# A two-layer transformer and RWKV kernel on one core: the order of the queues in the second layer's pipeline is rewritten

## The chip, the core and the metric

The kernel runs on one core of a Trainium2 chip. A core has five engines, each with a queue of its own that it works through strictly in order: TensorE (PE; loads of weights are shown as PEld), VectorE (DVE), ScalarE (ACT), GpSimd (POOL) and SyncE (SP), which here only issues DMAs. They meet through semaphores: an instruction may wait for a count that another engine raises. The metric is the device time of one launch in microseconds (us). All data are float32.

## The reference

Two blocks follow each other on x of shape (8, 256, 512). The first is a decoder layer: LayerNorm, self-attention, cross-attention to a context, and a feed-forward with a tanh-approximated GELU. The second is an RWKV-6 block, cut here to what matters:

```python
# first block, its end
ln_out = layernorm(x, ln3_s, ln3_b)
x = x + gelu(ln_out @ w1 + b1) @ w2 + b2
# second block
xa = _ln(x, ln1_w, ln1_b)
sx = concatenate([state[:, 1:2] - xa[:, :1], xa[:, :-1] - xa[:, 1:]], axis=1)
xxx = tanh((xa + sx * maa_x) @ maa_w1).reshape(b, l, 5, DM)
xxx = einsum('blfd,fde->blfe', xxx, maa_w2)
xm = xa[:, :, None] + sx[:, :, None] * (maa_stack + xxx)
xk, xw, xv, xr, xg = (xm[:, :, j] for j in range(5))
w = exp(-exp(time_decay + tanh(xw @ td_w1) @ td_w2))
r, k, v, g = xr @ Wr.T, xk @ Wk.T, xv @ Wv.T, silu(xg @ Wg.T)
def step(s, rkvw):                      # scanned over the 256 positions
    a = k_t[..., :, None] * v_t[..., None, :]
    out = einsum('bhi,bhij->bhj', r_t, u * a + s)
    return a + w_t[..., :, None] * s, out
x1 = x + groupnorm(out) * g @ Wo.T
xc = _ln(x1, ln2_w, ln2_b)
sx2 = concatenate([state[:, 0:1] - xc[:, :1], xc[:, :-1] - xc[:, 1:]], axis=1)
rr = sigmoid((xc + sx2 * ffn_maa_r) @ Wfr.T)
kk = square(relu((xc + sx2 * ffn_maa_k) @ Wfk.T))
return x1 + rr * (kk @ Wfv.T)
```

## The kernel before

`attention_block` computes both attentions for all eight sequences in the first 860 us or so and is not touched. `recurrent_block` does the rest as a software pipeline over the batch. Its six stages are the letters of `STAGES = "lfnasc"`:

- **l** loads a sequence and does the LayerNorm ahead of the feed-forward; PE turns the result (`hT3`).
- **f** is the feed-forward: `ff1(i)` for i = 0 to 7, ScalarE's `gelu(i)` on each, and `ff2(i)` for i = 0 to 7, which DVE adds to `xf` (`take_ff2`).
- **n** is the next LayerNorm (turned as `xaT`), its shift `sx` (POOL), `z` (DVE), the product `t1`, and the first two mixes.
- **a** makes the five mixes (`mix(a, f)` on PE, `shift(a, f)` on DVE, `add_xa(a, f)` on POOL), and from them k, td1/td2 (the decay), v, r, g, and `bonus`.
- **s** is the scan. DVE does it in eight steps, `step(s, u)`: a product k*v into a ring of two slots, a scan with the decay, a product with r. PE sums the rows of each step with `add_rows(s, u)`; ScalarE's `begin(s, u)` lays the start state into a slot and `take_rows` carries four steps' sums out.
- **c** is group norm (`dev`, `var`), the output product `wo`, a LayerNorm (ScalarE's `root(c, 1)`, DVE's `ln_apply`, turned as `xcT`), and the channel mix (`rr`, `kk`, `kv`).

The stages run on different sequences at the same time. In one *round* l works on sequence i, f on i-1, and so on to c on i-5. There are 13 rounds, 0 to 12: 0 to 4 fill the pipeline, 5, 6 and 7 hold all six stages (a loop of three), 8 to 12 drain it. On PE round 4 starts at 1113.4 us of the span, 5 at 1240.2, 6 at 1389.2, 7 at 1541.7, 8 at 1692.0, 9 at 1842.3, 10 at 1963.9, 11 at 2068.9 and 12 at 2158.4.

The order of work within a round is written out by hand, once for each engine, in a function `body(t)`; whoever's data is late stops its engine and all that stands behind. PE's `body` interleaves the stages, DVE's and ScalarE's follow it. Two things tie the queues together beside the data:

- PSUM banks. Stage a has three banks in rotation, c two, and l, f and n share two. A product may start only when the tile that was three (or two) places earlier in its bank has been taken. `bonus` follows g in stage a's list of tiles, so the second tile of `bonus` lies in the bank of the first tile of g, which DVE frees with its product into `gT`.
- The table sets of ScalarE: between a Gelu and a Sqrt, or a Sqrt and a Tanh, stands an `ACT_TABLE_LOAD`.

In DVE's `body`, the LayerNorm of c stands ahead of g and z:

```python
ln_apply(c, 1, xr, h2, c_links, c_std, c_h)      # waits for root(c, 1)
...
dve.wait_ge(tanh_g.sem, tanh_g.at(a, k + 1))     # gT: frees g's banks
...
dve.wait_ge(sx_made.sem, sx_made.at(n, 1))       # z, then step(s, 4)
```

## Time and profile before

| | |
|---|---|
| median of 3 runs | 2238.52 us (2238.12 to 2244.5) |
| the profiled execution | 2244.5 us, its span 2242.8 us |
| mean granted TensorE clock | 0.933 of full |
| PE busy | 1972.2 us (88%) |
| DVE busy | 1434.6 us (64%) |
| ACT busy | 859.1 us (38%) |
| POOL busy | 523.8 us (23%) |
| chain that ended last | PE 44% of the span, DVE 7%, ACT 3%, DMA 3% |

The shares are means over stages with different limits. Which engine leads in a round is read from the busy time in that round's window; where one engine stopped another, from the timeline, in which a row names its start, how long it lasted, the line, the tiles, the count of instructions, and in brackets how long the engine had been idle and who released it. Float32 matmuls are shown as two records each.

### The profile page before, as it was taken

To read this page: it belongs to the slowest core of one execution; us is meant where nothing else is said; L and a number is where in the kernel's file an instruction comes from. 1 tells how busy PE (TensorE), PEld (TensorE's weight loads), DVE (VectorE), ACT (ScalarE), POOL (GpSimd) and SP (SyncE) were. 2 spreads that over 40 slices of the span, in tenths; PEclk is the share of its full clock that TensorE was granted. 3 is DMA by queue.
4 is the path that set the end of the run, shared out by engine and by line. 5 is a ranking of instruction groups with operands and counts; after the bars stand their busy time and mean duration, and the time that the engine had idled before them with its cause. 6 is when DMAs were issued, how large, how long until landed. Compare 5 with 4: busy or idle time off the path is not lost.

```text
span 2242.8 us, 30164 instructions
## 1 busy us (share of the span) xinstructions
PE 1972.2 (88%) x11012; PEld 1352.9 (60%) x11012; DVE 1434.6 (64%) x2431; ACT 859.1 (38%) x2016; POOL 523.8 (23%) x248
## 2 busy tenths in 40 slices
PE   5789999999999854999998999999999998796455
PEld 4566676666665533667675766776767666564233
DVE  2366776666766430121388887787786878999951
ACT  2466676666665431222121422432423313231221
POOL 1233334334333230011020310302204103040100
PEclk9789999999999976999998999999999998888688
DMA  5000010000000005543545636447445454353321
GB/s 193 24 1 25 11 33 23 9 23 19 23 14 11 15 26 137 165 163 132 198 141 179 197 104 221 156 134 252 141 139 190 141 170 141 102 173 111 124 75 47
DMA packets 155185, 234.54 MB, mean 105 GB/s; under 512 B 24152, under 2 KB 72024, under 8 KB 155080
## 3 DMA queue, kind: packets, MB, share of 16 engines
q1 hardware_dynamic: 138184, 216.28, 29.3%
q10 hardware_dynamic: 16896, 16.80, 2.1%
...
## 4 chain that ended last, share of the span: by engine, by line
PE 44%; DVE 7%; ACT 3%; DMA 3%; issue 2%; SPq 2%; POOL 1%; POOLq 0%; ACTq 0%; DVEq 0%
PE b_f_bank L1511 10%; PE b_f_bank L1501 9%; PE b_a_bank L1534 8%; PE b_c_bank L1544 6%; PE b_a_bank L1553 4%; DVE b_ring L1739 3%; PE b_c_bank L1534 2%; PE b_y_bank L1573 2%; DVE b_ring L1728 1%; DMA b_o<-b_o_all 1%; PE b_c_bank L1553 1%; PE b_f_bank L1655 1%; DVE b_ring L1746 1%; POOL b_mixed L1417 1%; SPq L1348 0%
## 5 line engine op out<-in xcount | busy, mean ns | idle before, releaser
L299 POOL TENSOR_TENSOR a_prob<-a_prob,a_rowinv 128x1024 f32<-128x1024 f32 x128 | 242.4, 1894 | 511.0 <-DVE a_rowinv L657 510.9
L1739 DVE TENSOR_TENSOR_SCAN b_ring<-b_ws,b_ring 128x1028 f32<-128x1028 f32 x128 | 352.2, 2792 | 6.0 <-ACT b_ring L1951 3.1
L823 ACT ACTIVATE a_prob<-a_score,a_low 128x256 f32<-128x256 f32 x512 | 253.6, 497 | 246.7 <-DVE a_low L649 246.7
L1417 POOL TENSOR_TENSOR b_mixed<-b_mixed,b_xaT 128x1024 f32<-128x1024 f32 x40 | 120.0, 3000 | 620.9 <-DVE b_mixed L1756 620.9
L1511 PE MATMUL b_f_bank<-b_w_ring,b_f1T 128*128 128x512 f32 x512 | 240.2, 619 | 12.0 <-DMA b_w_ring<-in_w_dram 6.6
L1501 PE MATMUL b_f_bank<-b_hTf,b_w_ring 128*128 128x256 f32 x1024 | 236.4, 387 | 12.8 <-ACT b_xaT L1931 5.4
L1501 PEld LDWEIGHTS b_f_bank<-b_hTf,b_w_ring 128*128 128x128 f32 x1024 | 195.3, 193 | 48.9 <-issue 19.9
L649 DVE CUSTOM_DVE_ANT_0 a_score<-a_score,a_fill 128x256 f32<-128x256 f32 x512 | 196.6, 448 | 5.0 <-DVE a_score L636 0.2
L1788 DVE TENSOR_TENSOR b_xf<-b_f_bank,b_xf 128x512 f32<-128x512 f32 x64 | 44.0, 688 | 223.1 <-PE b_f_bank L1511 223.1
L636 DVE SCALAR_TENSOR_TENSOR a_score<-a_S,a_mask 128x1024 f32<-128x1024 f32 x128 | 150.8, 1220 | 51.9 <-PE a_S L435 51.9
L1511 PEld LDWEIGHTS b_f_bank<-b_w_ring,b_f1T 128*128 128x128 f32 x512 | 99.2, 198 | 130.8 <-issue 120.0
L1534 PE MATMUL b_a_bank<-b_mixed,b_shared 128*128 128x256 f32 x768 | 174.7, 385 | 3.1 <-POOL b_mixed L1417 3.1
L628 DVE TENSOR_SCALAR a_ctxT<-a_O,a_vec 128x256 f32<-128x256 f32 x64 | 31.0, 484 | 211.8 <-PE a_O L465 211.8
L1534 PEld LDWEIGHTS b_a_bank<-b_mixed,b_shared 128*128 128x128 f32 x768 | 148.4, 194 | 29.2 <-POOL b_mixed L1417 4.7
L449 PE MATMUL a_S<-a_ident,a_prob 128*128 128x128 f32 x1024 | 134.6, 289 | 22.6 <-DVE a_score L636 21.3
L1746 DVE TENSOR_TENSOR b_ring<-b_ring,b_rs 128x2048 f32<-128x2048 f32 x64 | 152.4, 2381 | 2.2
L1728 DVE TENSOR_TENSOR b_ring<-b_ks,b_vs 128x2048 f32<-128x2048 f32 x64 | 152.8, 2388 | 0.9 <-PE b_y_bank L1573 0.5
L449 PEld LDWEIGHTS a_S<-a_ident,a_prob 128*128 128x128 f32 x1024 | 125.5, 150 | 45.2 <-DVE a_score L636 26.3
L835 ACT ACTIVATE a_probT<-a_S 128x1024 f32<-128x1024 f32 x128 | 128.7, 1006 | 4.6 <-PE a_S L449 4.6
L1756 DVE SCALAR_TENSOR_TENSOR b_mixed<-b_a_bank,b_vec,b_sx 128x256 f32<-128x256 f32 x160 | 68.6, 478 | 90.1 <-PE b_a_bank L1553 90.1
L368 PE MATMUL a_G<-a_hT,a_w_qkv 128*128 128x256 f32 x512 | 118.4, 386 | 6.1 <-DMA a_w_qkv<-in_w_qkv_dram 5.0
L1573 PE MATMUL b_y_bank<-b_ring,b_same_quad 128*32 128x128 f32 x2048 | 74.6, 289 | 47.3 <-DVE b_ring L1746 47.2
...
## 6 DMA issues: line engine op xcount, KB each, us to landing
...
```

The costliest lines, as they stand in the source:

```text
L299: nc.gpsimd.tensor_tensor(two, two, inv.to_broadcast([P, 2 * TT, SEQ]), ALU.mult)\
L449: last = nc.tensor.transpose(S[:, j, k * SEQ + a * P:k * SEQ + (a + 1) * P], prob[:, HPG * (g % 2) + j, a * SEQ + k * P:a * SEQ + (k + 1) ...
L636: last = nc.vector.scalar_tensor_tensor(out=score[:, two, :], in0=S[:, 2 * pair:2 * pair + 2, :], scalar=-SCORE_SCALE, in1=mask[:, at:at + ...
L649: last = nc.vector.tensor_tensor_reduce(sc, sc, fill[:, at, a * SEQ:(a + 1) * SEQ], 1.0, 3.0e38, ALU.add, ALU.min, low[:, HPG * g + j, a:a ...
L823: last = nc.scalar.activation(prob[:, slot, a * SEQ:(a + 1) * SEQ], score[:, slot, a * SEQ:(a + 1) * SEQ], ACT.Exp, bias=low[:, head, a:a ...
L1417: nc.gpsimd.tensor_tensor(mixed[:, f % 2, :, :], mixed[:, f % 2, :, :], xaT[:, :, 1:SEQ + 1], ALU.add)\
L1501: last = nc.tensor.matmul(bank[:, m * SEQ:(m + 1) * SEQ], w1[:, cg, col_:col_ + P], hTf[:, cg, :], start=(cg == 0), stop=(cg == CG - 1))
L1511: last = nc.tensor.matmul(bank[:, :], f1T[:, quarter % 2, cg, at * P:(at + 1) * P], w2[:, cg, :], start=(cg == 0), stop=(cg == CG - 1))
L1534: last = nc.tensor.matmul(tile(name, k)[:, m * SEQ:(m + 1) * SEQ], w[:, c, (2 * k + m) * P:(2 * k + m + 1) * P], act[:, c, :], start=(c == ...
L1728: nc.vector.tensor_tensor(slot[:, :, :, 1:SEQ + 1], ks[:, :, :].unsqueeze(1).to_broadcast([P, JCOLS, IROWS, SEQ]), vs[:, u // 2 % 2, u % 2 ...
L1739: last = nc.vector.tensor_tensor_scan(x_, flat(ws[:, :, :]), x_, 0.0, ALU.mult, ALU.add)
L1746: nc.vector.tensor_tensor(x_, x_, rs[:, :, :].unsqueeze(1).to_broadcast([P, JCOLS, IROWS, SEQ]), ALU.mult).then_inc(weighed.sem, 1)
```

## The change

Only the order in the three `body` functions of PE, DVE and ScalarE is changed; POOL's and SP's stay. Nothing is added or taken away except table loads of ScalarE, which follow its order. On PE: `ff1(0)` goes behind k and mix 2; `add_rows` for steps 0, 1, 2, 3, 4, 5 and 7 go ahead of the feed-forward product that stood before them; mix 3 goes between `ff1(2)` and `ff1(3)`; `bonus` goes from behind `add_rows(4)` to before `xcT`. On DVE: `step(s, 7)` goes behind `take_ff2` 4 and 5. On ScalarE: `gelu(4)` goes behind `begin(5)` and `take_rows(0)`, and `root(c, 1)` behind `gelu(4)`; `root(l, 2)` goes behind `gelu(6)`, `gelu(7)` and `begin(7)`.

```diff
--- before.py
+++ after.py
@@ -1583,22 +1583,23 @@
             def body(t):
                 l, f, n, a, s, c = t.stages()
 
-                if f is not None:
-                    ff1(t, f, 0)
                 if a is not None:
                     pe.wait_ge(mix_made.sem, mix_made.at(a, 1))
                     project_T(a, "k", loaded("Wk", a), mixed[:, 0, :, :])
                     mix(a, 2)
+                if f is not None:
+                    ff1(t, f, 0)
+                if a is not None:
                     pe.wait_ge(mix_made.sem, mix_made.at(a, 2))
                     pe.wait_ge(*bank_free(a, "td1", 0))
                     for cg in range(CG):
                         last = nc.tensor.matmul(tile("td1", 0)[:, 0:SEQ], td_w1[:, cg, :], mixed[:, 1, cg, :],
                                                 start=(cg == 0), stop=(cg == CG - 1))
                     last.then_inc(full["a"].sem, 1)
+                if s is not None:
+                    add_rows(s, 0)
                 if f is not None:
                     ff1(t, f, 1)
-                if s is not None:
-                    add_rows(s, 0)
                 if a is not None:
                     pe.wait_ge(*emptied(a, "td1", 0))
                     by_group(a, "td2", lambda cg: td_w2[:, cg * P:(cg + 1) * P], lambda cg: tdt[:, :])
@@ -1613,20 +1614,22 @@
                     by_group(c, "var", lambda cg: mean_head[:, :], lambda cg: sq[:, cg, :])
                 if a is not None:
                     project_T(a, "v", W["Wv"], mixed[:, 0, :, :], (1,))
+                if s is not None:
+                    add_rows(s, 1)
+                if f is not None:
+                    ff1(t, f, 2)
+                if a is not None:
                     mix(a, 3)
-                if s is not None:
-                    add_rows(s, 1)
-                if f is not None:
-                    ff1(t, f, 2)
+                if f is not None:
                     ff1(t, f, 3)
                 if a is not None:
                     pe.wait_ge(mix_made.sem, mix_made.at(a, 4))
                     project_T(a, "r", W["Wr"], mixed[:, 1, :, :])
                     mix(a, 4)
+                if s is not None:
+                    add_rows(s, 2)
                 if f is not None:
                     ff2(t, f, 0)
-                if s is not None:
-                    add_rows(s, 2)
                 if c is not None:
                     pe.wait_ge(yg_made.sem, yg_made.at(c, 1))
                     project(c, "wo", loaded("Wo", c), o)
@@ -1638,10 +1641,13 @@
                 if n is not None:
                     pe.wait_ge(a_h.sem, a_h.at(n, 1))
                     turn(n, "xaT", xa, t)
+                if s is not None:
+                    add_rows(s, 3)
                 if f is not None:
                     ff1(t, f, 4)
-                if s is not None:
-                    add_rows(s, 3)
+                if a is not None:
+                    pe.wait_ge(rk_made.sem, rk_made.at(a, 1))
+                    by_group(a, "bonus", lambda cg: u_head[:, cg, :], lambda cg: mixed[:, 1, cg, :])
                 if c is not None:
                     pe.wait_ge(c_h.sem, c_h.at(c, 1))
                     turn(c, "xcT", sq[:, :, :].rearrange("p c t -> p (c t)").rearrange("p (a n) -> p a n", a=TT))
@@ -1656,13 +1662,10 @@
                                                     maa_w1[:, cg, m * P:(m + 1) * P], z[:, cg, :],
                                                     start=(cg == 0), stop=(cg == CG - 1))
                     last.then_inc(full_sem("t1"), 1)
+                if s is not None:
+                    add_rows(s, 4)
                 if f is not None:
                     ff2(t, f, 2)
-                if s is not None:
-                    add_rows(s, 4)
-                if a is not None:
-                    pe.wait_ge(rk_made.sem, rk_made.at(a, 1))
-                    by_group(a, "bonus", lambda cg: u_head[:, cg, :], lambda cg: mixed[:, 1, cg, :])
                 if c is not None:
                     pe.wait_ge(xr_made.sem, xr_made.at(c, 1))
                     project(c, "rr", W["Wfr"], g)
@@ -1670,11 +1673,10 @@
                     ff2(t, f, 3)
                 if c is not None:
                     project_T(c, "kk", loaded("Wfk", c), bv)
+                if s is not None:
+                    add_rows(s, 5)
                 if f is not None:
                     ff1(t, f, 6)
-                if s is not None:
-                    add_rows(s, 5)
-                if f is not None:
                     ff1(t, f, 7)
                 if c is not None:
                     pe.wait_ge(kk_made.sem, kk_made.at(c, 1))
@@ -1692,9 +1694,10 @@
                     turn(l, "hT3", xa, t)
                 if f is not None:
                     ff2(t, f, 6)
+                if s is not None:
+                    add_rows(s, 7)
+                if f is not None:
                     ff2(t, f, 7)
-                if s is not None:
-                    add_rows(s, 7)
                 if n is not None:
                     mix(n, 1)
 
@@ -1881,11 +1884,11 @@
                     if n is not None:
                         dve.wait_ge(*filled(n, "xaT", 1))
                     ln_apply(l, 2, x2, xa, l_links, l_std, l_h)
-                if s is not None:
-                    step(s, 7)
                 if f is not None:
                     take_ff2(f, 4)
                     take_ff2(f, 5)
+                if s is not None:
+                    step(s, 7)
                 if c is not None:
 
                     dve.wait_ge(*emptied(c, "rr", 1))
@@ -2048,8 +2051,6 @@
                     take(a, "r", rT, r_dram)
                 if s is not None:
                     begin(s, 4)
-                if c is not None:
-                    root(c, 1, c_var, c_std)
                 if a is not None:
                     for k in range(2):
                         act.wait_ge(*filled(a, "g", k))
@@ -2059,12 +2060,13 @@
                             .then_inc(tanh_g.sem, 1)
                 if n is not None:
                     take_ln(n, "xaT", xaT, "m_ln1_w", "m_ln1_b", 1)
-                if f is not None:
-                    gelu(f, 4)
                 if s is not None:
                     begin(s, 5)
                     take_rows(s, 0)
-                if c is not None:
+                if f is not None:
+                    gelu(f, 4)
+                if c is not None:
+                    root(c, 1, c_var, c_std)
                     take_ln(c, "xcT", xcT, "m_ln2_w", "m_ln2_b", 0)
                 if f is not None:
                     gelu(f, 5)
@@ -2085,14 +2087,13 @@
                             .then_inc(empty_sem("kk"), 1)
                     act.wait_ge(*emptied(c, "kk", 1))
                     nc.scalar.activation(sq[:, :, :], sq[:, :, :], ACT.Square).then_inc(kk_made.sem, 1)
+                if f is not None:
+                    gelu(f, 6)
+                    gelu(f, 7)
+                if s is not None:
+                    begin(s, 7)
                 if l is not None:
                     root(l, 2, l_var, l_std)
-                if f is not None:
-                    gelu(f, 6)
-                    gelu(f, 7)
-                if s is not None:
-                    begin(s, 7)
-                if l is not None:
                     take_hidden(l)
                 if s is not None:
                     take_rows(s, 1)
```

PE in a full round, from the turn of xaT on (L1573 is `add_rows`, L1501 `ff1(4)`, L1553 with `b_u_head` is `bonus`, L1524 the turn to `xcT`):

```order
+L1566 REGISTER_ALU
+L1573 MATMUL b_y_bank<-b_ring,b_same_quad 32x128 x16
 L1483 ISA
 L1501 MATMUL b_f_bank<-b_hTf,b_w_ring 128x256 x8
-L1566 REGISTER_ALU
-L1573 MATMUL b_y_bank<-b_ring,b_same_quad 32x128 x16
+L1551 REGISTER_ALU
+L1553 MATMUL b_a_bank<-b_mixed,b_u_head 128x256 x2
+L1551 REGISTER_ALU
+L1553 MATMUL b_a_bank<-b_mixed,b_u_head 128x256 x2
 L1520 REGISTER_ALU
 L1524 MATMUL b_c_bank<-b_ident,b_sq 128x128 x4
```

`add_rows(3)` moved ahead of `ff1(4)`, and both tiles of `bonus` now stand in front of `xcT`.

ScalarE in a full round, before, from `begin(4)` to the tanh of g (`b_std` waiting for `b_c_var` is `root(c, 1)`):

```order
-L1951 COPY b_ring<-b_s 128x8 [waits b_y_summed]
-L1922 ACT_TABLE_LOAD
-L1922 ACTIVATE b_std<-b_meanvar,b_eps_col 128x2 [waits b_c_var]
-L2055 REGISTER_ALU
-L2057 ISA [waits b_a_full]
-L2058 ACT_TABLE_LOAD
-L2058 ACTIVATE b_gT<-b_a_bank 128x512 [waits b_g_out]
```

ScalarE in a full round now, from `begin(5)` to the first copy for `xcT`:

```order
+L1954 COPY b_ring<-b_s 128x8 [waits b_y_summed]
+L1962 ISA [waits b_y_summed]
+L1963 ACTIVATE b_osum<-b_y_bank 128x512 [waits b_o_out]
+L1968 REGISTER_ALU
+L1970 ACTIVATE b_f1T<-b_f_bank,b_b_col 128x256 [waits b_f_full_f]
+L1970 ACTIVATE b_f1T<-b_f_bank,b_b_col 128x256
+L1925 ACT_TABLE_LOAD
+L1925 ACTIVATE b_std<-b_meanvar,b_eps_col 128x2 [waits b_c_var]
+L1929 ISA
+L1929 COPY b_xcT<-b_stateT 128x4
```

The root of c went from ahead of g's tanh to behind `begin(5)`, the rows taken out (L1963) and both halves of `gelu(4)`.

DVE near the end of a full round, before (L1728 to L1746 is `step(s, 7)`, L1788 a `take_ff2`):

```order
-L1776 TENSOR_SCALAR b_xa<-b_x,b_meanvar,b_rstd 128x512 x2
-L1728 TENSOR_TENSOR b_ring<-b_ks,b_vs 128x8x256
-L1732 REGISTER_ALU
-L1739 SCALAR_TENSOR_TENSOR b_ring<-b_ws,b_ring 128x1028 x2
-L1746 TENSOR_TENSOR b_ring<-b_ring,b_rs 128x8x256
-L1786 REGISTER_ALU
-L1787 REGISTER_ALU
-L1788 TENSOR_TENSOR b_xf<-b_f_bank,b_xf 128x512
-L1786 REGISTER_ALU
-L1787 REGISTER_ALU
-L1788 TENSOR_TENSOR b_xf<-b_f_bank,b_xf 128x512
```

DVE at the same place now (L1731 to L1749 is `step(s, 7)`, L1791 a `take_ff2`):

```order
+L1779 TENSOR_SCALAR b_xa<-b_x,b_meanvar,b_rstd 128x512 x2
+L1789 REGISTER_ALU
+L1790 REGISTER_ALU
+L1791 TENSOR_TENSOR b_xf<-b_f_bank,b_xf 128x512
+L1789 REGISTER_ALU
+L1790 REGISTER_ALU
+L1791 TENSOR_TENSOR b_xf<-b_f_bank,b_xf 128x512
+L1731 TENSOR_TENSOR b_ring<-b_ks,b_vs 128x8x256
+L1735 REGISTER_ALU
+L1742 SCALAR_TENSOR_TENSOR b_ring<-b_ws,b_ring 128x1028 x2
+L1749 TENSOR_TENSOR b_ring<-b_ring,b_rs 128x8x256
```

The step moved behind both takes.

## Rows read from the trace of the kernel before

**Rows 1.** busy time by window, round 7: window, length, then PE, PEld, DVE, ACT, POOL, PEclk, DMA

```profile
1541.70:1692.00 150.30, 147.29 (x776) 102.30 (x776) 117.41 (x102) 47.79 (x85) 31.49 (x10) 0.99 0.51 171
```

**Rows 2.** timeline of PE, round 7: start us, us, engine, line, names, count [idle before]

```profile
1574.78 1.99 PE L1553 MATMUL b_a_bank<-b_t,b_maa_w 32*128 32x256 f32 x8
1576.70 1.08 PE L1573 MATMUL b_y_bank<-b_ring,b_same_quad 128*32 128x128 f32 x32
1577.71 7.17 PE L1501 MATMUL b_f_bank<-b_hTf,b_w_ring 128*128 128x256 f32 x32
1584.72 7.07 PE L1534 MATMUL b_a_bank<-b_mixed,b_Wr 128*128 128x256 f32 x32
```

**Rows 3.** timeline of POOL, round 7: the add behind shift 3

```profile
1577.83 4.09 POOL L1417 TENSOR_TENSOR b_mixed<-b_mixed,b_xaT 128x1024 f32<-128x1024 f32 x1 [8.37 <-DVE b_mixed L1756]
```

**Rows 4.** timeline of PE, round 7: g, ff1(4), xcT, ff2(2), rr

```profile
1608.69 7.07 PE L1534 MATMUL b_a_bank<-b_mixed,b_shared 128*128 128x256 f32 x32
1617.45 3.72 PE L1501 MATMUL b_f_bank<-b_hTf,b_w_ring 128*128 128x256 f32 x16 [0.82 <-ACT b_xaT L1931]
1622.12 1.10 PE L1524 MATMUL b_c_bank<-b_ident,b_sq 128*128 128x128 f32 x8
1629.96 3.60 PE L1511 MATMUL b_f_bank<-b_w_ring,b_f1T 128*128 128x512 f32 x8
1636.33 7.03 PE L1544 MATMUL b_c_bank<-b_Wfr,b_g 128*128 128x512 f32 x16
```

**Rows 5.** timeline of ScalarE: gelu(4), a sqrt table load, and root(c) in round 11

```profile
1621.21 0.84 ACT L1967 ACTIVATE b_f1T<-b_f_bank,b_b_col 128x256 f32<-128x256 f32 x2 [1.60 <-PE b_f_bank L1501]
1655.44 1.28 ACT L1922 ACT_TABLE_LOAD   x1
2115.87 0.29 ACT L1922 ACTIVATE b_std<-b_meanvar,b_eps_col 128x2 f32<-128x2 f32 x1 [9.61 <-DVE b_meanvar L1768]
```

**Rows 6.** timeline of DVE: z, step 4, g of stage c; gT; the apply

```profile
1620.38 1.68 DVE L1849 SCALAR_TENSOR_TENSOR b_z<-b_sx,b_vec,b_xaT 128x256 f32<-128x256 f32 x4 [3.27 <-POOL b_sx L1452]
1621.97 2.29 DVE L1728 TENSOR_TENSOR b_ring<-b_ks,b_vs 128x2048 f32<-128x2048 f32 x1
1632.68 1.67 DVE L1859 SCALAR_TENSOR_TENSOR b_g<-b_sx,b_vec,b_xcT 128x256 f32<-128x256 f32 x4
1909.20 1.29 DVE L1844 SCALAR_TENSOR_TENSOR b_gT<-b_gT,b_a_bank 128x512 f32<-128x512 f32 x2
2116.40 1.00 DVE L1776 TENSOR_SCALAR b_sq<-b_xr,b_meanvar,b_rstd 128x512 f32<-128x512 f32 x2
```

**Rows 7.** timeline of DVE, round 7: step 6 first and last, a take

```profile
1650.17 2.29 DVE L1728 TENSOR_TENSOR b_ring<-b_ks,b_vs 128x2048 f32<-128x2048 f32 x1
1657.02 2.29 DVE L1746 TENSOR_TENSOR b_ring<-b_ring,b_rs 128x2048 f32<-128x2048 f32 x1
1676.80 0.69 DVE L1788 TENSOR_TENSOR b_xf<-b_f_bank,b_xf 128x512 f32<-128x512 f32 x1 [3.95 <-PE b_f_bank L1511]
```

**Rows 8.** timeline of PE, round 7: mix(0) and the ff2 pair behind hT3

```profile
1676.69 1.99 PE L1553 MATMUL b_a_bank<-b_t,b_maa_w 32*128 32x256 f32 x8
1680.38 8.83 PE L1511 MATMUL b_f_bank<-b_w_ring,b_f1T 128*128 128x512 f32 x16 [0.67 <-ACT b_hTf L1977]
```

**Rows 9.** timeline of PE, rounds 4 and 8: waits and what ran behind them

```profile
1225.42 1.16 PE L1524 MATMUL b_f_bank<-b_ident,b_xa 128*128 128x128 f32 x8 [1.64 <-DVE b_xf L1788]
1227.25 10.11 PE L1511 MATMUL b_f_bank<-b_w_ring,b_f1T 128*128 128x512 f32 x16 [0.67 <-ACT b_hTf L1977]
1713.88 1.99 PE L1553 MATMUL b_c_bank<-b_o,b_dev_head 128*128 128x256 f32 x8 [0.95 <-POOL b_o L1428]
1718.00 5.39 PE L1534 MATMUL b_a_bank<-b_mixed,b_shared 128*128 128x256 f32 x16 [2.13 <-POOL b_mixed L1417]
```

**Rows 10.** timeline of DVE and ScalarE, round 10: shift 3 and root(c)

```profile
1991.51 1.74 DVE L1756 SCALAR_TENSOR_TENSOR b_mixed<-b_a_bank,b_vec,b_sx 128x256 f32<-128x256 f32 x4 [3.37 <-PE b_a_bank L1553]
...
2023.19 0.30 ACT L1922 ACTIVATE b_std<-b_meanvar,b_eps_col 128x2 f32<-128x2 f32 x1 [12.13 <-DVE b_meanvar L1768]
```

8 lines of the change are left out of this document (4 added, 4 removed).

## Prediction, made before the changed kernel was run

> **What bounds the kernel now.** I read the busy shares of the windows by round first, then the PE timeline, and only then the other engines around its few gaps. In round 7 PE is busy for 147.3 of 150.3 us and DVE for 117.4 [rows 1]: from round 5 to 8 PE's own queue is the bound, and any new wait of PE is paid in full. DVE is next; it works in queue order and has some 33 us idle per round, but in lumps, so a chain that passes through DVE can still stop PE. In rounds 9 and 10 there is no feed-forward for PE and DVE leads: it waited 3.4 us for the mix-3 product and little else [rows 10]. The first 860 us (the attention part) and rounds 0 to 3 are not touched, or only where nothing waits.
>
> **The change part by part.** The sum is made against the profiled run, 2244.5 us for a span of 2242.8, which is 6 us above the median of the runs shown; the difference is applied to the median, 2238.5.
>
> *k before ff1(0), add_rows earlier in seven places.* The PE work is the same, only its order changes. `add_rows(3)` now stands between the turn to xaT and ff1(4), which waited 0.82 us for ScalarE at that place [rows 4]: about 0.8 us gained. k needs nothing that is late. `add_rows` 0 to 2 come when DVE's steps are done. I give these nothing else.
>
> *A: mix(3) moved behind ff1(2).* Before, mix(3) started at 1574.78 and r at 1584.72, 9.94 us later [rows 2]; between them lay mix(3), add_rows (1.01) and two ff1, 7.0 together. Now only mix(3) and one ff1 lie between: 9.94 - 1.01 - 3.5 = 5.4 us. But r needs DVE's shift of mix 3 and then POOL's add, which began 3.05 us after mix(3) and took 4.09 us [rows 3] because DVE's step 2 runs beside it; it ended at 7.14 us. The same 7.14 stands in rounds 4 to 8. PE waits 7.2 - 5.4 = **1.8 us** in each of these five.
>
> *B and C: ScalarE's root(c) behind gelu(4), bonus ahead of xcT.* This is the largest term. The LayerNorm of stage c stands in DVE's queue ahead of gT, z and step 4. It needs `std` from ScalarE, and now ScalarE first takes gelu(4), which needs ff1(4) of PE. Let S be the start of ff1(4). gelu(4) starts at S + 3.76 (1617.45 to 1621.21) and takes 0.84 [rows 4, 5]; a table load of 1.28 follows [rows 5], so `std` starts at 5.9; DVE's apply starts 0.53 after `std` starts (2115.87 to 2116.40), takes 1.00, the two gT 1.29 (less a small overlap) [rows 6]. So gT(0) is done at S + 8.1, and z begins at S + 8.7. PE reaches bonus's second bank at S + 3.55 + 0.95 = 4.5 (bonus is as long as mix(3), 1.9 us for both banks [rows 2]). That bank is g's first and is free only when gT(0) is done: PE stops for 3.6 us, and xcT stands behind it.
>
> *D: add_rows(4) ahead of ff2(2).* z takes 1.59 (1620.38 to 1621.97), step 4 then 10.71 (to 1632.68; POOL's sx2 runs beside it) [rows 6]: it ends at S + 8.7 + 1.6 + 10.7 = S + 21.0. PE arrives at S + 9.1 + 7.84 (xcT, ff1(5), t1, from 1622.12 to 1629.96 [rows 4]) = 17.0 and waits again. Then add_rows 1.0 and ff2 3.5: rr starts at S + 25.5. S itself is 8.9 after g's start (8.76 as before, less the wait of 0.82, plus add_rows 1.01). From g to rr that is 34.4 us, where it was 1636.33 - 1608.69 = 27.64 [rows 4]. **6.8 us** lost, the 0.8 already counted, in rounds 5 to 8. Without POOL beside step 4 it would be 5.1: step 6 took 9.1 alone (1650.17 to 1657.02 + 2.29 [rows 7]).
>
> *E: DVE's step 7 behind the takes of ff2(4) and ff2(5); add_rows(7) ahead of ff2(7).* Let F be the end of ff2(5) (1676.7). The take and hand-over use 0.7 (it took 0.69 [rows 7]), step 7 some 9.1, so it is done at F + 9.8. PE does mix(0), hT3 and ff2(6): the first two 3.7 (1676.69 to 1680.38 [rows 8]) and 3.5, so it is there at F + 7.2: a wait of **2.6 us**. In round 8, where hT3 is missing, it is F + 5.4 and 4.4 us. Behind step 7 on DVE stand the takes of kv, shift(0) and the next round's mix, which end just when the next k wants them. SP loads the next scan's rows when step 7's operations are done. The round now ends at F + 16.2 (add_rows, ff2, mix(1) behind the wait) and the next scan begins some 4 us later, so the rows still leave about 12 us ahead of their use; I cost them at nothing, and they would be next.
> root(l) behind gelu(7) makes DVE wait about 5 us after step 6, but hT3 comes 15 us later and hides it.
>
> *The clock.* After such waits the granted clock falls from 2.4 to 1.2 GHz for a while. After a wait of 2.13 us 16 matmuls took 5.39 instead of 3.6, and after a wait of 1.64 the ff2 pair took 10.11 instead of 7.1 [rows 9]: 1.8 and 3.0 us, mean 2.4. After 0.82 us nothing was lost [rows 4]. Of the three waits A, C/D and E I count two at 2.4, since the loss after C only shortens D's wait: 4.8 per round. The bounds are nothing and three times 3.0.
>
> *What comes back.* Since add_rows(7) stands one ff2 earlier, the o rows leave about 3.5 us earlier against the round's end. In round 8 POOL waited for them and PE lost 0.95 + 2.13 + 1.8 = 4.9 us [rows 9]: gone. In round 4 hT3 waited 1.64 for DVE's late takes, with 3.0 of clock behind: gone, but there is no c stage there, so add_rows(5) and the weight load behind bonus come about 2.5 us late.
>
> *The sum.* Rounds 5 to 7: 3 x (1.8 + 6.8 + 2.6 + 4.8) = 48.0. Round 8: 1.8 + 6.8 + 4.4 - 4.9 + 4.8 = 12.9. Round 4: 1.8 + 2.5 + 2.6 - 1.6, clock 4.8 - 3.0: 7.1. Rounds 9 to 11, where DVE leads: mix(3) is one add_rows later in 9 and 10 (1.0 each); root(c) now waits for add_rows(3), two copies and a table load. In round 10 `std` came at 2023.19 [rows 10] and now comes about 2.8 later, in round 9 about 1 (the z there gets cheaper), in round 11 0.35: 6.2. Together +74 us: 2238.5 + 74 = **2312 us**.
>
> At one place a page would make it larger. The Trainium skill, "ScalarE: Activation LUTs", section "What ACT_TABLE_LOAD costs", counts a drain of about 1.38 us in front of each load; in this trace the sqrt load stands behind a square with no idle time before it [rows 5], so I add none. With the drain my estimate for C would grow by 1.4 in four rounds, some 5.5 us in all.
>
> **The rivals.**
> 1. *The waits come, the clock stays.* For it: waits of 0.8 cost no clock; against it: the pairs above. The same sum without new clock terms: 33.6 + 8.1 + 2.3 (round 4 keeps its gain of 3.0) + 6.2 = 50: 2289.
> 2. *Every wait costs a full 3.0 and the lateness carries over* through the row loads into step 0: 3 x 20.2 + 17.1 + 11.3 + 8 = 97: 2336.
> 3. *The other side: the earlier add_rows win.* If `std` came before PE had finished ff1(4) and bonus(0), that is, if the chain of 8.1 us were under 4.5, C and D would vanish and what remains is 0.8 in five rounds, 4.9 in round 8 and 4.6 in round 4: -13, 2225. It needs gelu(4), the load, the root, DVE's apply and gT(0) to be done within one us of ff1(4)'s end; the rows make that 4.5. A and E would have to vanish too.
> 4. *Nothing to see*: the waits fall into slack that I read as PE work. With 3 us idle in 150 [rows 1] there is none; 2238.
>
> **How the numbers follow.** The forecast 0.62, rival 1 0.19, rival 2 0.13, rival 3 0.03, rival 4 0.03. My range runs from the low bound (no clock loss and 5.1 for C/D, 1.7 less in four rounds: about +43, and a few us for what I left at nothing) to rival 2: 2278 to 2336. A measurement here tells 0.3% (7 us) from no change: faster 0.03, same 0.03, slower 0.94.
>
> **What would show it.** In rounds 5 to 8 of the profile of the changed kernel: r waits about 1.8 us for POOL; bonus's second pair or xcT waits 3 to 4 us for DVE's gT; add_rows(4) waits for DVE's last product of step 4, add_rows(7) for that of step 7; PE's share in a full round falls from 98% to about 90% and rounds last about 166 us. ScalarE's `std` for stage c comes after a gelu. The 0.8 us wait ahead of ff1(4) is gone, and POOL does not hold up v in round 8. I am wrong if these rounds still last 150 us, if PE waits at bonus for less than 1 us, or if the large new wait stands at a place not named here.

## The result

| | before | changed |
|---|---|---|
| median | 2238.55 us (4 runs, 2238.12 to 2244.5) | 2307.98 us (4 runs, 2306.11 to 2308.73) |
| profiled execution, its span | 2244.5, 2242.8 us | 2310.25, 2308.5 us |
| mean granted TensorE clock | 0.933 | 0.929 |

The ratio is 1.0303, with a 95% interval of 1.0288 to 1.0319: the changed kernel is 3% slower, 69.4 us by the medians and 65.7 us by the two traces. The forecast was 2312 us.

The page of the changed kernel: span and instructions, then for each engine busy time, share of the span and instructions.

```profile
span 2308.5 us, 30146 instructions
PE 1986.5 (86%) x11012; PEld 1360.5 (59%) x11012; DVE 1434.1 (62%) x2431; ACT 836.4 (36%) x1998; POOL 522.7 (23%) x248
```

DVE and POOL do the same work as before; ScalarE has 18 instructions fewer. PE is busy for 14 us more with as many instructions: its matmuls ran at the lower clock for longer (mean granted clock 0.929 against 0.933). The rest, over 50 us, is waiting. Round 7 in the view by windows (window, length, then PE, PEld, DVE, ACT, POOL, clock, DMA) answers to [rows 1]:

```profile
1568.90:1739.50 170.60, 151.77 (x777) 104.76 (x776) 116.38 (x105) 44.01 (x82) 29.93 (x10) 0.96 0.45 151
```

This window begins where the last product of round 6 ends on PE, the one of [rows 1] only at the first product of round 7, 1.3 us later. Counted alike, from 1540.4 to 1692.0, the round before lasted 151.6 us with 4.3 us of PE idle; now it lasts 170.6 us with 18.8 us idle, and PE is busy for 4.5 us more. The waits of PE over rounds 5 to 8 (who waited, for whom, us in all, times, the longest):

```profile
PE b_y_bank L1573 <- DVE b_ring L1749: 23.3, 8, 4.4
PE b_a_bank L1553 <- DVE b_gT L1847: 14.0, 4, 3.5
PE b_a_bank L1534 <- issue: 6.6, 2, 4.8
PE b_a_bank L1534 <- POOL b_mixed L1417: 6.4, 4, 1.6
PE b_a_bank L1534 <- DVE b_mixed L1759: 2.6, 2, 1.5
```

From the top: `add_rows(4)` and `add_rows(7)` waiting for DVE's steps, `bonus` for the bank of g, two gaps in k with no releaser ("issue"), r waiting for POOL, and two waits at the start of k that the view puts down to DVE's mix. Where they stand in round 7, and what ran behind them, is in PE's timeline:

```profile
1566.93 1.99 PE L1553 MATMUL b_a_bank<-b_t,b_maa_w 32*128 32x256 f32 x8
1570.40 1.77 PE L1534 MATMUL b_a_bank<-b_mixed,b_shared 128*128 128x256 f32 x7 [1.48 <-DVE b_mixed L1759]
1576.98 8.15 PE L1534 MATMUL b_a_bank<-b_mixed,b_shared 128*128 128x256 f32 x25 [4.81 <-issue]
...
1621.56 3.72 PE L1534 MATMUL b_a_bank<-b_mixed,b_Wr 128*128 128x256 f32 x16 [1.62 <-POOL b_mixed L1417]
...
1662.40 1.13 PE L1553 MATMUL b_a_bank<-b_mixed,b_u_head 128*128 128x256 f32 x4 [3.50 <-DVE b_gT L1847]
...
1675.28 1.94 PE L1573 MATMUL b_y_bank<-b_ring,b_same_quad 128*32 128x128 f32 x32 [3.97 <-DVE b_ring L1749]
1677.15 5.72 PE L1511 MATMUL b_f_bank<-b_w_ring,b_f1T 128*128 128x512 f32 x8
1682.71 1.88 PE L1544 MATMUL b_c_bank<-b_Wfr,b_g 128*128 128x512 f32 x4
...
1732.97 1.08 PE L1573 MATMUL b_y_bank<-b_ring,b_same_quad 128*32 128x128 f32 x32 [2.52 <-DVE b_ring L1749]
1733.98 3.70 PE L1511 MATMUL b_f_bank<-b_w_ring,b_f1T 128*128 128x512 f32 x8
```

The waits stand at the four places that were forecast (r, bonus, add_rows(4), add_rows(7)). The stops of 1.48 and 4.81 us at k, the first product of the round, are a fifth place that was not. There the name of the releaser misleads. k may start when POOL has added xaT to mix 0, and POOL's row

```profile
1566.40 2.17 POOL L1417 TENSOR_TENSOR b_mixed<-b_mixed,b_xaT 128x1024 f32<-128x1024 f32 x1 [67.42 <-DVE b_mixed L1759]
```

ends at 1568.57, 0.35 us before PE is through with mix(1) at 1568.92. What k waited for is in the last section. The chain behind bonus is to be seen on ScalarE and DVE of the same round; first ScalarE:

```profile
1658.07 0.84 ACT L1970 ACTIVATE b_f1T<-b_f_bank,b_b_col 128x256 f32<-128x256 f32 x2 [2.43 <-PE b_f_bank L1501]
1658.92 1.28 ACT L1925 ACT_TABLE_LOAD   x1
1660.22 0.29 ACT L1925 ACTIVATE b_std<-b_meanvar,b_eps_col 128x2 f32<-128x2 f32 x1
```

And DVE:

```profile
1660.55 0.17 DVE L1776 RECIPROCAL b_rstd<-b_std 128x2 f32<-128x2 f32 x1 [10.90 <-ACT b_std L1925]
1660.75 1.00 DVE L1779 TENSOR_SCALAR b_sq<-b_xr,b_meanvar,b_rstd 128x512 f32<-128x512 f32 x2
1661.66 1.28 DVE L1847 SCALAR_TENSOR_TENSOR b_gT<-b_gT,b_a_bank 128x512 f32<-128x512 f32 x2
1662.86 1.67 DVE L1852 SCALAR_TENSOR_TENSOR b_z<-b_sx,b_vec,b_xaT 128x256 f32<-128x256 f32 x4
```

ff1(4) began at 1654.31; gelu(4) 3.8 us later, `std` 5.9, z 8.6. DVE stood idle for 10.9 us, waiting for `std`, and then did everything that PE wanted in one go. One row also bears on the page weighed in the prediction, the Trainium skill's "ScalarE: Activation LUTs", section "What ACT_TABLE_LOAD costs", which counts a drain of about 1.38 us with every switch of the table set: the load starts at 1658.92, when gelu ends (1658.07 + 0.84), and the root 0.02 us after the load. No drain of 1.38 us is to be seen, neither ahead of the load nor behind it.

### The profile page after: what moved, and what is told of

It reads as the page before. It is cut to its first block, busy times and chain, and to the rows that moved or that the text cites. A ratio compares the mean times of both kernels' runs of the same rounds, so it can differ in the third digit from the quotient of the medians.

```text
span 2308.5 us, 30146 instructions
## 1 busy us (share of the span) xinstructions
PE 1986.5 (86%) x11012; PEld 1360.5 (59%) x11012; DVE 1434.1 (62%) x2431; ACT 836.4 (36%) x1998; POOL 522.7 (23%) x248
## 4 chain that ended last, share of the span: by engine, by line
PE 41%; DVE 12%; issue 3%; ACT 3%; POOL 2%; DMA 2%; SPq 1%; ACTq 0%; POOLq 0%; DVEq 0%
PE b_f_bank L1511 9%; PE b_a_bank L1534 8%; PE b_f_bank L1501 8%; PE b_c_bank L1544 7%; DVE b_ring L1742 5%; PE b_a_bank L1553 2%; PE b_c_bank L1534 2%; PE b_y_bank L1573 2%; DVE b_ring L1731 2%; DVE b_ring L1749 2%; POOL b_mixed L1417 1%; PE b_c_bank L1553 1%; DVE b_mixed L1759 1%; DMA b_o<-b_o_all 1%; DMA b_Wfr<-in_Wfr_dram 0%
## 5 line engine op out<-in xcount | busy, mean ns | idle before, releaser
L1742 DVE TENSOR_TENSOR_SCAN b_ring<-b_ws,b_ring 128x1028 f32<-128x1028 f32 x128 | 357.3, 2832 | 3.4 <-DMA b_ws<-b_w_all 0.5
L1501 PE MATMUL b_f_bank<-b_hTf,b_w_ring 128*128 128x256 f32 x1024 | 236.5, 387 | 3.3 <-ACT b_hTf L1980 1.3
L1501 PEld LDWEIGHTS b_f_bank<-b_hTf,b_w_ring 128*128 128x128 f32 x1024 | 194.4, 193 | 40.3 <-issue 14.4
L1534 PE MATMUL b_a_bank<-b_mixed,b_shared 128*128 128x256 f32 x768 | 178.4, 390 | 10.6 <-issue 6.6
L1791 DVE TENSOR_TENSOR b_xf<-b_f_bank,b_xf 128x512 f32<-128x512 f32 x64 | 44.0, 688 | 217.8 <-PE b_f_bank L1511 217.8
L1731 DVE TENSOR_TENSOR b_ring<-b_ks,b_vs 128x2048 f32<-128x2048 f32 x64 | 154.2, 2410 | 0.4
L1573 PE MATMUL b_y_bank<-b_ring,b_same_quad 128*32 128x128 f32 x2048 | 77.7, 298 | 84.5 <-DVE b_ring L1749 84.5
L1749 DVE TENSOR_TENSOR b_ring<-b_ring,b_rs 128x2048 f32<-128x2048 f32 x64 | 148.7, 2323 | 2.2
L1970 ACT ACTIVATE b_f1T<-b_f_bank,b_b_col 128x256 f32<-128x256 f32 x128 | 53.7, 471 | 208.4 <-PE b_f_bank L1501 208.3
```

What stands on the lines that cost most here:

```text
L1501: last = nc.tensor.matmul(bank[:, m * SEQ:(m + 1) * SEQ], w1[:, cg, col_:col_ + P], hTf[:, cg, :], start=(cg == 0), stop=(cg == CG - 1))
L1534: last = nc.tensor.matmul(tile(name, k)[:, m * SEQ:(m + 1) * SEQ], w[:, c, (2 * k + m) * P:(2 * k + m + 1) * P], act[:, c, :], start=(c == ...
L1731: nc.vector.tensor_tensor(slot[:, :, :, 1:SEQ + 1], ks[:, :, :].unsqueeze(1).to_broadcast([P, JCOLS, IROWS, SEQ]), vs[:, u // 2 % 2, u % 2 ...
L1742: last = nc.vector.tensor_tensor_scan(x_, flat(ws[:, :, :]), x_, 0.0, ALU.mult, ALU.add)
L1749: nc.vector.tensor_tensor(x_, x_, rs[:, :, :].unsqueeze(1).to_broadcast([P, JCOLS, IROWS, SEQ]), ALU.mult).then_inc(weighed.sem, 1)
```

## The experiments

The changed kernel and the kernel before share most of their order, so the first four runs put one move back at a time, and then all three. The lines of a diff are against the kernel that its run starts from.

### root(c) back, alone

```diff
                     begin(s, 4)
+                if c is not None:
+                    root(c, 1, c_var, c_std)
...
                 if c is not None:
-                    root(c, 1, c_var, c_std)
                     take_ln(c, "xcT", xcT, "m_ln2_w", "m_ln2_b", 0)
```

> The changed kernel with root(c) back at its old place on ScalarE, ahead of the tanh of g; all else stays changed (gelu(4) late, bonus ahead of xcT, add_rows early). Theory (what the trace of the changed kernel shows: PE stands 3.5 us at bonus's second bank and 2.3 to 4.0 at add_rows(4)): the wait at bonus goes, z starts 2.9 us after ff1(4) would have, step 4 ends 24.0 us after g's start, add_rows(4) still waits about 1.9 us. g to rr falls from 34.4 to 37.3 us to 28.6. Four rounds give back 5.8 plus about 1.6 of clock, the draining rounds 3.8: 2308 - 33 = about 2275. Rival (bonus ahead of xcT is itself what stops PE, through g's bank): at most the table load and gelu are gained, under 2 us a round: 2300.

Measured: 2279.19 us (2277.92 to 2279.65), ratio 1.0172 (1.0145 to 1.0200): 28.8 us back. The waits of PE from round 5 to 8:

```profile
PE b_y_bank L1573 <- DVE b_ring L1749: 20.2, 8, 4.4
PE b_a_bank L1534 <- POOL b_mixed L1417: 6.4, 4, 1.6
PE b_a_bank L1534 <- issue: 6.3, 2, 3.4
```

The 14.0 us for `gT` are gone; those for POOL stay. add_rows(4) still waits some 2.1 us, because DVE's step 4 is not late any more but add_rows(4) itself is early.

### mix(3) back, alone

```diff
                     project_T(a, "v", W["Wv"], mixed[:, 0, :, :], (1,))
+                    mix(a, 3)
...
                     ff1(t, f, 2)
-                if a is not None:
-                    mix(a, 3)
```

> The changed kernel with mix(3) back ahead of add_rows(1) and ff1(2); all else stays changed. Theory: r's wait of 1.54 to 1.62 us for POOL goes in rounds 4 to 8 (8 us), and DVE's shift of mix 3 starts 1 us earlier in rounds 9 and 10 (2 us): 2308 - 10 = 2298. Rival (the wait also costs clock, 2.4 us each, as the prediction had it for two waits in three): 2308 - 20 = 2288. Rival (the wait only passes on to C, whose chain begins later on PE, so nothing is gained): 2306.

Measured: 2296.76 us (2292.41 to 2304.67), ratio 1.0256 (1.0219 to 1.0294): 11.2 us. PE's waits for POOL at r are gone in rounds 4 to 8: 8 us of waiting, and in rounds 9 and 10 r waits 4.18 instead of 5.19 us.

### DVE's step 7 back, alone

```diff
+                if s is not None:
+                    step(s, 7)
                 if f is not None:
                     take_ff2(f, 4)
                     take_ff2(f, 5)
-                if s is not None:
-                    step(s, 7)
```

> The changed kernel with DVE's step 7 back ahead of the takes of ff2(4) and ff2(5); all else stays changed, add_rows(7) ahead of ff2(7) too. Theory: the waits of add_rows(7) go, 2.5 us in rounds 4 to 7 and 4.35 in round 8, with 0.7 and 1.5 of clock behind two of them; hT3 waits 1.6 in round 4 again with up to 3.0 of clock: 2308 - 12 = 2296. Rival (the late DVE at the round's end is also what makes the loop's first products wait, 1.1 to 1.5 us for DVE's mix, and the idle stretches of 1.8 and 4.8 us behind them in rounds 6 and 7): 8 us more, 2288.

Measured: 2284.66 us (2279.66 to 2287.52), ratio 1.0191 (1.0162 to 1.0221): 23.3 us, where the waits of add_rows(7) sum to 14.4 us in rounds 4 to 8. The rival was near in the time and had the place; its cause, k waiting for DVE's mix, is not what the traces show. PE's waits from round 5 to 8:

```profile
PE b_a_bank L1553 <- DVE b_gT L1847: 14.0, 4, 3.5
PE b_y_bank L1573 <- DVE b_ring L1749: 8.9, 4, 4.0
PE b_a_bank L1534 <- POOL b_mixed L1417: 6.4, 4, 1.6
...
PE b_a_bank L1534 <- issue: 1.4, 2, 0.9
```

And the timeline of PE behind the jump of round 7, the product k:

```profile
1560.83 1.78 PE L1534 MATMUL b_a_bank<-b_mixed,b_shared 128*128 128x256 f32 x7
1563.13 5.55 PE L1534 MATMUL b_a_bank<-b_mixed,b_shared 128*128 128x256 f32 x25 [0.53 <-issue]
```

k starts without a stop, the gap behind its first seven records is 0.53 us instead of 4.81, and the other 25 take 5.55 us instead of 8.15. From the end of the round before to mix 2, PE needs 8.1 and 7.8 us in rounds 6 and 7, where the changed kernel needs 12.6 and 16.2: 12.9 us come back at the two jumps. So a late step 7 costs twice, at add_rows(7) and at the start of the next round of the loop, and the second cost is no wait for k's operand (see the last section).

### All three back

> The changed kernel with all three put back (root(c), mix(3), step 7). What stays changed: k ahead of ff1(0), add_rows early, bonus ahead of xcT, gelu(4) and root(l) late. Theory: the three are nearly all of the loss. What is left is add_rows(4), which waits about 1.9 us for DVE in four rounds, against 4.9 us back in round 8 and 0.8 in five: 2238 to 2246. Rival (the parts add up and nothing else is in it): 2308 - 33 - 10 - 12 = 2253. Rival (some other move costs as well, k ahead of ff1(0) at the loop's start or bonus): 2255 or more, with a wait in the trace at that place.

Measured: 2243.27 us (10 runs, 2240.22 to 2245.82), ratio 1.0013 (1.0000 to 1.0025). The single gains sum to 63.3 us and the joint one is 64.7. Each single gain is known to some 6 us (its interval), so within that the three costs add. What is left of PE's waits in rounds 5 to 8:

```profile
PE b_y_bank L1573 <- DVE b_ring L1748: 8.3, 4, 2.1
...
PE b_a_bank L1534 <- issue: 1.6, 2, 1.1
```

And what ran behind one of them, add_rows(4) and ff2(2) in PE's timeline:

```profile
1632.01 1.90 PE L1573 MATMUL b_y_bank<-b_ring,b_same_quad 128*32 128x128 f32 x32 [2.08 <-DVE b_ring L1748]
1633.83 4.52 PE L1511 MATMUL b_f_bank<-b_w_ring,b_f1T 128*128 128x512 f32 x8
```

### And add_rows(4) back behind ff2(2)

```diff
-                if s is not None:
-                    add_rows(s, 4)
                 if f is not None:
                     ff2(t, f, 2)
+                if s is not None:
+                    add_rows(s, 4)
```

> The changed kernel with root(c), mix(3) and DVE's step 7 back at their old places, and now also add_rows(4) back behind ff2(2); k first, bonus ahead of xcT and the other five add_rows stay early. What was left of the chain of step 4 was three waits of 2.08 and one of 2.01 us ahead of add_rows(4), and 1.24 in round 4. My theory: ff2(2), 3.6 us, covers all of them: 3 x 2.08 + 2.01 + 1.24 = 9.5 us less than the 2243.3 of the kernel with three undone: 2234 us, some 4 us faster than before. Rival: step 4 ends late because DVE is late, so the wait returns at rr or at add_rows(5), and the time stays near 2243. Second rival: each of those waits also cost clock behind it (2 us), then 2227.

Measured: 2231.28 us (2226.9 to 2232.97, 6 runs), ratio 0.9964 (0.9952 to 0.9976): 12 us less, and a kernel that is faster than before. The four waits went; rr now waits 0.7 to 0.8 us for DVE in rounds 5 to 8. It gave 2.5 us more than the waits it removed. Part of that is clock: behind two of the four waits, in rounds 5 and 7, add_rows and ff2 had run 1.7 us slower (1.90 and 4.52 us, in the two rows above, against 1.08 and 3.60); behind the other two, of 2.08 and 2.01 us, they ran at full clock.

So the change holds four moves that cost (28.8 + 23.3 + 11.2 + 12.0 = 75.3 us, each taken at its own step) and a rest that is some 8 us faster than the kernel before (ratio 0.9964). The moves of that rest (add_rows 0, 1, 2, 3, 5 and 7, k, bonus, gelu(4), root(l)) were not all taken one by one.

### root(c) late in the kernel before

```diff
-                if c is not None:
-                    root(c, 1, c_var, c_std)
...
-                if f is not None:
-                    gelu(f, 4)
                 if s is not None:
                     begin(s, 5)
                     take_rows(s, 0)
+                if f is not None:
+                    gelu(f, 4)
                 if c is not None:
+                    root(c, 1, c_var, c_std)
```

> The kernel before with one edit: ScalarE's root(c) behind gelu(4) (and gelu(4) behind begin(5) and the rows' copy). bonus stays behind add_rows(4). The chain then still runs to xcT: std starts 5.9 us after ff1(4), DVE's apply ends at 7.4, and PE is there after ff1(4) 3.55 and add_rows(3) 1.0 = 4.5: xcT waits 2.9 us in rounds 5 to 8. step 4 ends at 21.0 after ff1(4) starts; add_rows(4) is reached at 4.5 + 2.9 + 7.8 + 3.5 = 18.7 and waits 2.3. Together 5.2 in four rounds = 21, clock 1.7 each = 7, rounds 9 to 11 +5: 2238.5 + 33 = 2271 us. So root(c) would cost about the same without bonus ahead of xcT. Rival: bonus's place makes the loss, and root(c) alone costs only the wait of add_rows(4) or less: 2238.5 + 9 to 14 = 2250.

Measured: 2272.01 us (2269.89 to 2275.35), ratio 1.0150 (1.0134 to 1.0166), 33 us slower, as the theory had it, but with other parts. From g to rr it takes 34.5 us in each of rounds 5 to 8, against 27.6 before. PE's timeline, round 7:

```profile
1633.74 1.08 PE L1573 MATMUL b_y_bank<-b_ring,b_same_quad 128*32 128x128 f32 x32
1639.29 1.48 PE L1524 MATMUL b_c_bank<-b_ident,b_sq 128*128 128x128 f32 x8 [4.47 <-DVE b_sq L1776]
...
1652.70 1.08 PE L1573 MATMUL b_y_bank<-b_ring,b_same_quad 128*32 128x128 f32 x32 [0.29 <-DVE b_ring L1746]
```

xcT waits 4.47 us, not 2.9: in this kernel gelu(4) stands behind the copy of the rows, which needs add_rows(3), and add_rows(3) stands behind ff1(4) here. That wait then covers most of add_rows(4)'s: 0.29 us, not 2.3. The edit moves gelu(4) as well; that gelu(4) alone costs nothing of this size is seen where the root alone was put back. So the late root is what costs, and bonus ahead of xcT only moves the place where PE stops.

### Step 7 late in the kernel before

The edit is the reverse of the one above, made in the kernel before.

> The kernel before with one edit: DVE's step 7 behind the takes of ff2(4) and ff2(5). PE's order is that of before, with add_rows(7) behind ff2(7) and ff1(0) ahead of k. Theory: the edit hurts only together with the early add_rows(7). ff2(5) ends at 1676.7 in round 7, step 7 would end 9.8 us later at 1686.5, and add_rows(7) is reached at 1689.1: no wait. DVE then does the take of kv, the residual, shift(0), two takes and shift(1) in 7.2 us, to 1693.8, and k is reached at 1695.6. So 2238.5, at most 2242. Rival: most of the 23 us that undoing the step gave back came from DVE being late, whatever PE does: then k or mix(1) waits and it is 2250 or more. Second rival: the extra late o rows delay the scans behind: 2245.

Measured: 2250.78 us (10 runs, 2241.95 to 2256.13), ratio 1.0038 (1.0023 to 1.0052). The theory said no difference; by the ratio it is 8.5 us slower, between the second rival (6.5) and the first (11.5 or more), and neither named the place. (The kernel before had a median of 2241.48 us in the runs beside this one, beside k first alone, and beside the two kernels made from the kernel before with PE's loop written out; there the ratio is to be read and not the difference to 2238.5.) add_rows(7) indeed never waits in the full rounds. What the theory left out is the loop's jump, ahead of ff1(0). The chain of work at the jump of round 7 (start, us, what):

```profile
1541.99 0.49 DVE b_xf L1788
1542.48 0.03 issue
1542.51 0.69 DVE b_xf L1788
1543.19 2.61 issue
1545.80 3.35 PE b_f_bank L1501 x7
1549.15 1.32 issue
```

The same place in PE's timeline:

```profile
1545.80 3.35 PE L1501 MATMUL b_f_bank<-b_hTf,b_w_ring 128*128 128x256 f32 x7 [3.42 <-issue]
1550.47 4.00 PE L1501 MATMUL b_f_bank<-b_hTf,b_w_ring 128*128 128x256 f32 x9 [1.32 <-issue]
```

ff1(0) needs the bank that DVE's last take frees at 1543.20, and PE's first matmul comes 2.6 us after that, so the late take explains at most the first 0.8 us of the stop. In the kernel before, the gap there is 1.32 us. With the slow matmuls behind the gaps, the jumps into rounds 6 and 7 cost 17.6 us here and 8.5 us in the kernel before (table in the last section): 9.1 us, about all of the difference.

### PE's loop written out

In two kernels PE's three rounds of the loop are written one behind the other, so that PE never jumps; the other engines keep theirs.

```diff
-            with eng.Fori(0, BATCH - len(STAGES) + 1) as i:
-                body(Round(STAGES, STAGES, i + (len(STAGES) - 1)))
+            if eng is nc.tensor:
+                for i in range(BATCH - len(STAGES) + 1):
+                    body(Round(STAGES, STAGES, i + (len(STAGES) - 1)))
+            else:
+                with eng.Fori(0, BATCH - len(STAGES) + 1) as i:
+                    body(Round(STAGES, STAGES, i + (len(STAGES) - 1)))
```

In the changed kernel:

> The changed kernel with PE's loop over rounds 5 to 7 written out, so that PE takes no jump; the other engines keep their loop. In its trace PE stands for 1.82 us (round 6) and 4.81 us (round 7) in the first product after the jump with nothing that it waits for, and the rest of that product takes 7.15 and 8.15 us instead of 5.56. Theory: this is the jump back, whose instructions arrive late; written out, both gaps and the slow matmuls behind them go, and also at least part of the wait of 1.08 and 1.48 for the mix: 6.6 + 1.6 + 2.6 = 10.8 us less, 2297 us. Rival: the gap is the end of the wait seen elsewhere (PE is fed late whatever it runs), and the time stays at 2308. Second rival: only the gaps go, the slow matmuls remain, since they follow the wait for the mix: 2301.

Measured: 2294.55 us (2288.55 to 2297.6), ratio 1.0254 (1.0238 to 1.0269), 13.4 us less than the changed kernel by the medians and 11 by the ratios. PE's timeline at the start of round 7:

```profile
1556.66 1.99 PE L1557 MATMUL b_a_bank<-b_t,b_maa_w 32*128 32x256 f32 x8
1558.58 7.17 PE L1538 MATMUL b_a_bank<-b_mixed,b_shared 128*128 128x256 f32 x32
```

k runs through in 7.17 us, with no wait and no gap. Its mix was no earlier: POOL's add ended at 1558.30, again 0.35 us before PE was through with mix(1). So the gaps of 1.82 and 4.81 us, the slow matmuls behind them, and also the waits of 1.08 and 1.48 us that the view puts down to DVE's mix, all belong to the jump. (add_rows(7) still waits 2.45 us just before.)

In the kernel before:

> The kernel before with PE's loop over rounds 5 to 7 written out, the order unchanged. Theory: the gaps at the jump (1.77, 0.91, 1.32, 1.23, together 5.2 us) go, and the slow matmuls behind them (2.9 us): 2230.5. Rival: only the gaps go: 2233.5. Second rival: it gives as much as in the changed kernel, 13 us (2225), since the jump costs the same whether PE waited before it or not.

Measured: 2239.83 us (11 runs, 2237.38 to 2248.93), ratio 1.0001 (0.9988 to 1.0014). The gaps are gone from the trace, and yet the time is the same; all three theories missed. In its trace PE waits for POOL at dev and v in round 6 and at v in round 7, where before it did so only in round 8 [rows 9]:

```profile
1410.80 1.99 PE L1557 MATMUL b_c_bank<-b_o,b_dev_head 128*128 128x256 f32 x8 [0.94 <-POOL b_o L1432]
1414.92 3.72 PE L1538 MATMUL b_a_bank<-b_mixed,b_shared 128*128 128x256 f32 x16 [2.12 <-POOL b_mixed L1421]
...
1563.13 3.72 PE L1538 MATMUL b_a_bank<-b_mixed,b_shared 128*128 128x256 f32 x16 [1.08 <-POOL b_mixed L1421]
```

These are 4.1 us of the 5.2 that the gaps were: a PE that comes earlier runs into POOL. The remaining 4 us of the expectation (1.1 of gaps, 2.9 of slow matmuls) are about the width of the interval, so where they went is not settled. The trace of the kernel before is of an execution of 2244.5 us, 3 us above the median of 2241.48; what its jumps cost in the others is not recorded.

### Versions of the kernel before

k and mix 2 ahead of ff1(0), alone:

> The kernel before with one edit on PE: k and mix 2 ahead of ff1(0). In the kernel before, PE's gaps at the loop's jump are 1.77, 0.91, 1.32 and 1.23 us, with 2.9 us of slow matmuls behind them; where k is first they were 1.31 and 0.80 and no slow matmul. Theory: k first is worth the difference, 3.1 + 2.9 = 6 us: 2232.5. The rest of the gain of the kernel with three edits (9 us) is add_rows(3). Rival: all gaps belong to the jump and move about at random, k first is worth nothing: 2238.5, and all 9 us come from the two add_rows. Second rival: k, without ff1(0) to cover it, waits for the mix at each round's start, 1 us each: 2243.

Measured: 2247.82 us (2246.56 to 2251.03, 5 runs), ratio 1.0033 (1.0020 to 1.0046): 7 us slower. The second rival came nearest, but the stop is at the jump only, not in every round, and it is no wait for the mix: k's mix was ready 6.6 us before PE was through with mix(1) in round 6. At the jump of round 7:

```profile
1541.78 2.73 PE L1534 MATMUL b_a_bank<-b_mixed,b_shared 128*128 128x256 f32 x7 [1.84 <-DVE b_mixed L1757]
1545.32 7.50 PE L1534 MATMUL b_a_bank<-b_mixed,b_shared 128*128 128x256 f32 x25 [0.81 <-issue]
```

In the traces the two jumps cost 2.2 us more than in the kernel before, and the two traced executions differ by as much (2246.56 against 2244.5); the other 5 us of the medians are not found.

With add_rows(3) and add_rows(7) moved as well:

```diff
                     turn(n, "xaT", xa, t)
-                if f is not None:
-                    ff1(t, f, 4)
                 if s is not None:
                     add_rows(s, 3)
+                if f is not None:
+                    ff1(t, f, 4)
...
                     ff2(t, f, 6)
-                    ff2(t, f, 7)
                 if s is not None:
                     add_rows(s, 7)
+                if f is not None:
+                    ff2(t, f, 7)
```

> The kernel before with three of the change's edits on PE alone: k and mix 2 ahead of ff1(0), add_rows(3) ahead of ff1(4), add_rows(7) ahead of ff2(7). DVE and ScalarE as before. Gains expected: the wait of 0.82 ahead of ff1(4) in four rounds (3.3), the loss at v and dev of round 8 (4.9, of which some 2 came back as a smaller wait in the kernel with three edits undone, so 3), and the gaps at the loop's start 5.2 us in all against 1.6 there (3.6): 2238.5 - 10 = 2229 us. Rival: POOL and DVE lead in the rounds after 8, and shift what PE gains into later waits, as in the kernel with three undone: 2236, no difference that can be told. Second rival: add_rows(7) one ff2 earlier waits for step 7, 1 us in each round, since DVE has it right behind ln_apply: 2243.

Measured: 2229.49 us (2225.15 to 2232.55, 5 runs), ratio 0.9954 (0.9940 to 0.9967), the lowest median with the loop, though not to be told from the 2231.28 above. At the same jump:

```profile
1536.00 1.78 PE L1534 MATMUL b_a_bank<-b_mixed,b_shared 128*128 128x256 f32 x7
1538.58 5.56 PE L1534 MATMUL b_a_bank<-b_mixed,b_shared 128*128 128x256 f32 x25 [0.80 <-issue]
```

The two add_rows are worth 18 us on top of k first, and 14 us between the two traced executions. The traces have these parts: 3.4 us ahead of ff1(4), less 1.4 us that add_rows(4) now waits for DVE; some 4 us at v and dev of round 8 (one wait of 1.08 us is left of 0.95, 2.12 and slow matmuls); and 8.3 us at the two jumps, where k now starts without a stop and goes at full clock. That makes 14. The expectation had the sum right, but not its parts: k first, alone, gives nothing and costs 7 us. No run moved add_rows(3) or add_rows(7) alone, so which of the two the jumps need, and whether k first is then of any use, is not shown.

The same with PE's loop written out:

> The kernel before with k and mix 2 ahead of ff1(0), add_rows(3) ahead of ff1(4), add_rows(7) ahead of ff2(7), and PE's loop written out. With the loop it took 2229.5, with gaps of 1.31 and 0.80 us at the jump and no slow matmuls there. Theory: these two gaps are all there is to gain: 2227.4. Rival: part of the loop's cost is spread over the round (registers set ahead of each wait), then 2224 or less. Second rival: later waits in rounds 9 to 12 take it back: 2229.5.

Measured: 2231.25 us (2222.72 to 2234.94, 6 runs), ratio 0.9949 (0.9932 to 0.9966), no different from the one with the loop; 2 us more or less can't be told here. In its trace no gap is left at the start of a round. With the loop the two jumps had cost 2.4 us, which is less than these runs can tell.

## Why the prediction came out as it did, step by step

Times by round, each from the end of the last product of the round before on PE, in the two traces: round 4 took 3.4 us more (7.1 forecast), rounds 5, 6 and 7 13.2, 13.1 and 19.0 (16.0 each, 48.0 in all; 45.3 measured), round 8 10.6 (12.9), the rest 7.7 (6.2).

- *A, mix(3)*: r waits 1.54 to 1.62 us in rounds 4 to 8; 1.8 was forecast. Held. Undoing it alone gave these 8 us and little more, 11.2 us, of which rounds 9 and 10 have 2.
- *B and C, root(c) and bonus*: the second bank of bonus waits 3.51 us (3.6 forecast), and `std` follows ff1(4) by 5.9 us as worked out. Held. root(c) alone, without bonus's move, costs as much; the prediction took the two together and did not see that bonus's move is harmless without the late root.
- *D, add_rows(4)*: from g to rr it takes 34.4 us in round 8, to the tenth what was forecast, and 36.1, 36.3 and 37.3 in rounds 5 to 7, where the clock's loss comes on top. Held.
- *E, step 7*: add_rows(7) waits 2.5 us in rounds 4 to 7 and 4.35 in round 8 (2.6 and 4.4 forecast). Held. So did "end just when the next k wants them": in round 7 k's mix was made 0.35 us before PE was there. What the step left out is the loop's jump, where k stopped all the same. Of the 23.3 us that step 7 was worth, 14.4 are the waits at add_rows(7) and 12.9 lay at the two jumps; ahead of hT3 in round 4 PE then waits 3.7 us for DVE, which takes some of it back.
- *The clock*: this term was mis-sized. 4.8 us was forecast in each of rounds 4 to 8, 24 in all, for two of three waits; some 10 came. r after its wait took 7.17 us in round 7, ff2 after add_rows(7)'s 3.70: nothing lost. Behind add_rows(4)'s wait the slow clock cost 1.7, 1.8 and 2.9 us in rounds 5, 6 and 7 by the times from g to rr, and nothing in round 8. Behind bonus's wait it cost 1.4, 1.7 and 1.7 us in rounds 5, 6 and 8 (from the second bank of bonus to t1, 6.7 to 7.0 us against 5.3 in round 7); as the prediction had it, this only shortened the wait of add_rows(4) (2.3 to 2.7 us against 3.97). Beside these, add_rows(7) with the ff2 behind it lost 1.5 and 2.3 us in rounds 4 and 8. The measured pairs of [rows 9] were right, but their mean was laid on places that behaved otherwise.
- *The first product of a round*: not foreseen at all. In round 7 it cost 1.48 + 4.81 us and 2.6 of slow matmuls, where the kernel before had 2.6 us of gaps; in round 6 it cost no more than before. Over both, the jumps took 6.1 us more than in the kernel before. This miss and the one on the clock, of some 14 us, have opposite signs, so that the forecast came within 4 us of the median is partly luck.
- *What comes back*: v and dev of round 8 and the 0.8 us ahead of ff1(4) were gained, as forecast. Round 4 was costed 3.7 us too high; its weight load and its clock were only guessed.
- *The rest*: bonus waits in rounds 9 and 10 too (3.69 and 3.20 us), r 1.0 more. As forecast in sum, 7.7 against 6.2.
